# New instruction orders on all five engines of a four-layer graph network kernel

### Which function is being tuned?

```python
def _layernorm(x): ...          # (x - mean) / sqrt(var + 1e-5), no weights
h = jnp.maximum(_layernorm(x), 0.0)
x = x + relu(heads(tanh(adj * (h Wp C)(h Wp)^T) @ (h Wp)))        # 8 heads
h = jnp.maximum(_layernorm(x), 0.0)
A = adj + I;  d = A.sum(-1) ** -0.5
x = x + (A * d * d^T) @ (h @ W + b)
h = jnp.maximum(_layernorm(x), 0.0)
Wh = h @ W;  e = leaky_relu(Wh @ a1 + (Wh @ a2)^T, 0.2)
attention = softmax(where(adj > 0.5, e, -9e15), axis=1)
x = x + elu(attention @ Wh)
h = jnp.maximum(_layernorm(x), 0.0)
x = x + adj @ (relu(adj @ relu(adj @ (h @ W1) + b1) @ W2 + b2) @ W3) + b3
# x is 64 x 128 x 256 float32, adj is 64 x 128 x 128 of 0 and 1, all weights 256 x 256
```

### Which lines change?

Nearly every number in `START` is new, so that the order of steps changes on TensorE, VectorE, ScalarE and GpSimd. The rows that move most around the scaled adjacency and the mask are shown; the order of the loads is the same. Two lists, `GCN_HALVES` and `ATT_HALVES`, name the streams whose second and third layers are multiplied in halves; they name all four, so both new branches for whole operands are never taken.

```diff
-    gcn_lo=(16.18,),
+    gcn_lo=(15.32,),
-    att_lo=(32.13,),
+    att_lo=(28.89,),
-    conv1_w_lo=(24.02,),
+    conv1_w_lo=(20.17,),
-    conv2_w_lo=(34.19,),
-    conv3_w_lo=(21.13,),
+    conv2_w_lo=(31.19,),
+    conv3_w_lo=(25.76,),
-    degrees=(14.46, 21.58, 21.25, 23.62),
-    lap_a=(22.37, 26.98, 31.18, 25.26),
-    adj_mask=(14.78, 34.18, 21.07, 23.05),
-    lap_b=(28.51, 23.32, 30.48, 12.9),
-    lap_c=(29.32, 29.9, 35.43, 27.93),
+    degrees=(13.21, 16.26, 17.72, 13.74),
+    lap_a=(13.7, 23.16, 22.23, 30.26),
+    adj_mask=(13.54, 37.45, 34.33, 25.34),
+    lap_b=(16.69, 14.63, 21.54, 17.37),
+    lap_c=(24.78, 24.2, 28.32, 37.19),
-    normalise1=(24.57, 24.33, 28.21, 31.68, 33.94, 35.02, 36.43, 37.4),
+    normalise1=(23.92, 27.0, 27.97, 30.95, 33.69, 34.53, 40.09, 39.39),
-    ah=(49.4, 51.87, 59.13, 56.47, 62.33, 68.85, 65.09, 63.21),
+    ah=(48.38, 50.11, 57.43, 55.39, 66.32, 66.66, 63.05, 60.77),
-    residual3=(70.24, 66.39, 79.51, 75.86, 84.4, 83.97, 81.67, 83.54),
+    residual3=(72.69, 73.03, 78.63, 80.35, 82.78, 82.35, 80.78, 81.92),
...
+    GCN_HALVES = (0, 1, 2, 3)
+    ATT_HALVES = (0, 1, 2, 3)
...
             def gcn(q):
-                pe.wait_ge(s_w_lo["gcn"], 1)
-                pe.wait_ge(s_hT_lo[1], nth("relu1_lo", q))
-                by_nodes(bank_of(q)[:, 0:D], q, Wg_r, hT_r[q // PAIR]).then_inc(s_gcn_ps, 1)
+                s = q // PAIR
+                if s in GCN_HALVES:
+                    pe.wait_ge(s_w_lo["gcn"], 1)
+                    pe.wait_ge(s_hT_lo[1], nth("relu1_lo", q))
+                    last = by_nodes(bank_of(q)[:, 0:D], q, Wg_r, hT_r[s])
+                else:
+                    pe.wait_ge(s_w_gcn, 16)
+                    pe.wait_ge(s_hT_hi[1], nth("relu1", q))
+                    last = by_nodes_whole(bank_of(q)[:, 0:D], q, Wg_sb, hT[s])
+                last.then_inc(s_gcn_ps, 1)
```

More of the change, by code:

```diff
@@ L6 @@
 START = dict(
-    heads_hi=(7.41,),
-    heads_lo=(9.66,),
-    gcn_hi=(15.51,),
-    gcn_lo=(16.18,),
-    att_cols=(17.4,),
-    att_hi=(25.38,),
-    att_lo=(32.13,),
-    conv1_w_hi=(19.94,),
-    conv1_w_lo=(24.02,),
-    conv2_w_hi=(33.53,),
-    conv2_w_lo=(34.19,),
-    conv3_w_hi=(20.46,),
-    conv3_w_lo=(21.13,),
[L20 to L42, removed]
-    degrees=(14.46, 21.58, 21.25, 23.62),
-    lap_a=(22.37, 26.98, 31.18, 25.26),
-    adj_mask=(14.78, 34.18, 21.07, 23.05),
-    lap_b=(28.51, 23.32, 30.48, 12.9),
-    lap_c=(29.32, 29.9, 35.43, 27.93),
@@ L48 @@
[L48 to L51, removed]
-    normalise1=(24.57, 24.33, 28.21, 31.68, 33.94, 35.02, 36.43, 37.4),
[L53 to L84, removed]
-    ah=(49.4, 51.87, 59.13, 56.47, 62.33, 68.85, 65.09, 63.21),
-    ah_out=(50.04, 52.51, 59.78, 57.47, 64.94, 69.5, 65.74, 63.86),
-    ah_lo=(52.67, 53.0, 60.22, 59.52, 67.08, 69.91, 66.75, 66.06),
@@ L88 @@
[L88 to L98, removed]
@@ L99 @@
-    support3_out=(67.89, 64.68, 77.56, 74.71, 83.11, 82.39, 80.37, 81.23),
-    conv3=(69.29, 65.54, 78.87, 75.22, 83.77, 83.33, 81.03, 82.9),
-    residual3=(70.24, 66.39, 79.51, 75.86, 84.4, 83.97, 81.67, 83.54),
-    store=(170.71, 166.85, 179.97, 176.32, 184.9, 184.45, 182.13, 184.0),
+    heads_hi=(7.11,),
+    heads_lo=(9.53,),
+    gcn_hi=(14.21,),
+    gcn_lo=(15.32,),
+    att_cols=(18.05,),
+    att_hi=(24.54,),
+    att_lo=(28.89,),
+    conv1_w_hi=(19.46,),
+    conv1_w_lo=(20.17,),
@@ new lines @@
+    conv2_w_hi=(20.46,),
+    conv2_w_lo=(31.19,),
+    conv3_w_hi=(25.05,),
+    conv3_w_lo=(25.76,),
+    bias_less_one=(36.49,),
+    stats0=(3.14, 3.66, 6.38, 6.05, 8.09, 8.42, 11.64, 10.74),
+    variance0=(3.6, 4.12, 6.83, 6.9, 8.74, 8.87, 12.1, 12.16),
+    scale0=(3.86, 4.77),
+    normalise0=(4.71, 5.63, 8.94, 9.24, 10.15, 10.44, 15.97, 15.67),
+    scale0p=(None, 7.16, 9.13, 12.42),
+    transpose0g=(5.18, 6.09),
+    relu0g=(5.88, 7.63),
+    project0g=(7.11, 8.31),
+    project_out=(9.48, 13.5, 16.73, 23.83),
@@ new lines @@
+    transform=(10.36, 16.11, 17.61, 25.18),
+    transform_out=(11.53, 17.44, 19.98, 26.35),
+    to_nodes=(14.17, 18.15, 25.72, 28.73),
+    nodes_out=(15.01, 20.98, 28.17, 34.34),
+    scores=(13.18, 18.9, 22.86, 27.0),
+    mask_scores0=(14.54, 21.38, 24.2, 29.82),
+    tanh0=(15.78, 22.88, 27.23, 33.4),
+    mask_scores1=(16.59, 20.25, 25.53, 28.3),
+    tanh1=(18.51, 21.94, 28.65, 29.6),
+    attend=(19.88, 24.0, 29.76, 34.99),
+    attend_out=(21.46, 25.83, 30.92, 36.29),
+    back=(22.41, 26.48, 31.58, 37.22),
@@ new lines @@
+    residual0=(23.24, 23.58, 27.29, 27.63, 32.42, 33.35, 38.46, 38.12),
+    degrees=(13.21, 16.26, 17.72, 13.74),
[3 more added lines that the diff above has]
+    lap_c=(24.78, 24.2, 28.32, 37.19),
+    transpose0=(None, 9.7, 10.91, 16.66),
+    relu0=(None, 10.4, 12.01, 17.92),
+    relu0_lo=(None, 11.07, 12.64, 19.47),
+    project=(None, 11.8, 14.7, 20.91),
+    normalise1=(23.92, 27.0, 27.97, 30.95, 33.69, 34.53, 40.09, 39.39),
@@ new lines @@
+    square1=(26.83, 32.2, 32.6, 33.0, 35.48, 37.91, 42.73, 39.89),
+    scale1=(27.42, 32.79, 34.8, 33.69, 37.76, 45.52, 43.32, 40.87),
+    transpose1=(24.86, 31.08, 29.17, 31.36, 34.36, 38.48, 40.87, 39.79),
+    relu1=(25.57, 31.67, 30.54, 31.94, 35.88, 40.55, 43.51, 40.81),
+    relu1_lo=(26.67, 32.09, 31.21, 32.76, 36.74, 42.01, 44.3, 41.3),
+    gcn=(27.93, 32.72, 32.02, 33.66, 37.66, 44.82, 46.86, 41.85),
+    gcn_out=(29.43, 33.95, 36.36, 34.79, 38.8, 46.53, 48.41, 43.52),
+    laplacian=(30.61, 34.59, 38.87, 35.99, 39.52, 47.56, 48.95, 44.16),
@@ new lines @@
+    residual1=(31.54, 35.4, 41.63, 37.07, 40.35, 48.87, 49.8, 45.28),
+    normalise2=(33.09, 36.1, 42.34, 37.86, 41.05, 50.84, 50.51, 45.94),
+    square2=(35.08, 36.77, 44.15, 38.31, 41.56, 52.94, 51.12, 46.69),
+    scale2=(35.7, 38.71, 44.73, 39.5, 42.14, 54.07, 51.71, 49.12),
+    transpose2=(33.49, 38.65, 43.23, 38.98, 41.45, 51.26, 51.09, 46.63),
+    relu2=(34.82, 39.18, 44.55, 40.29, 42.47, 52.03, 51.77, 47.46),
+    relu2_lo=(35.78, 39.65, 44.96, 40.72, 42.88, 53.49, 52.36, 48.09),
+    wh=(36.25, 40.17, 45.96, 42.53, 43.46, 54.05, 53.34, 49.08),
@@ new lines @@
+    wh_out=(37.53, 41.18, 47.09, 43.78, 45.24, 55.48, 54.36, 50.42),
+    spread=(38.36, 41.74, 47.68, 44.31, 45.84, 56.52, 54.89, 50.95),
+    z_out=(38.76, 42.22, 48.6, 44.99, 46.44, 57.25, 55.23, 51.52),
+    logits=(39.18, 42.62, 49.59, 45.74, 47.89, 57.65, 55.63, 52.07),
+    exp=(39.5, 43.13, 49.95, 46.06, 48.22, 58.76, 56.11, 52.56),
+    reciprocal=(40.02, 43.91, 50.77, 47.23, 48.8, 59.56, 56.63, 53.08),
+    normalise_probs=(40.38, 44.22, 51.0, 47.57, 49.91, 59.81, 56.86, 53.58),
+    product=(41.09, 44.71, 51.5, 48.11, 50.44, 61.1, 57.32, 54.94),
@@ new lines @@
+    elu_exp=(41.95, 45.61, 52.3, 48.85, 53.34, 61.95, 58.16, 55.85),
+    elu_relu=(43.2, 46.2, 52.71, 49.27, 55.83, 62.68, 58.58, 56.27),
+    residual2=(43.98, 46.91, 53.16, 50.18, 58.18, 63.33, 59.24, 57.24),
+    stats3=(44.63, 47.35, 53.81, 51.75, 61.21, 63.76, 59.67, 57.86),
+    variance3=(45.66, 47.81, 54.27, 52.28, 61.94, 64.55, 60.45, 58.51),
+    scale3=(46.52, 48.06, 54.86, 52.53, 62.19, 64.8, 60.7, 58.76),
+    normalise3=(47.73, 49.2, 56.76, 54.74, 64.07, 65.94, 62.23, 59.9),
+    residual2_bias=(66.54, 65.86, 69.29, 63.73, 68.6, 67.91, 69.97, 67.23),
@@ new lines @@
+    ah=(48.38, 50.11, 57.43, 55.39, 66.32, 66.66, 63.05, 60.77),
+    ah_out=(49.69, 50.86, 58.5, 56.5, 67.67, 67.93, 63.81, 61.52),
+    ah_lo=(51.1, 51.42, 58.92, 56.91, 68.67, 68.35, 64.22, 63.0),
+    conv1=(51.89, 59.39, 69.14, 64.9),
+    conv1_out=(53.61, 60.39, 70.39, 66.69),
+    conv1_hi=(54.47, 61.59, 71.6, None),
+    conv1_lo=(54.94, 62.06, 72.07, None),
+    support2=(55.71, 56.64, 63.39, 64.2, 72.82, 73.5, 70.89, 68.18),
+    support2_out=(57.89, 57.63, 64.56, 66.43, 74.79, 74.52, 72.39, 69.68),
@@ new lines @@
+    conv2=(58.33, 67.09, 75.79, 74.21),
+    conv2_out=(59.15, 68.46, 76.54, 75.05),
+    conv2_hi=(60.03, 69.33, 77.5, None),
+    conv2_lo=(60.53, 70.33, 77.95, None),
+    support3=(62.34, 61.32, 71.76, 74.98, 80.08, 78.7, 77.64, 76.78),
+    support3_out=(68.19, 67.4, 75.76, 76.1, 81.41, 79.84, 79.14, 78.27),
+    conv3=(70.78, 67.96, 76.56, 79.53, 81.85, 81.22, 79.64, 81.1),
+    residual3=(72.69, 73.03, 78.63, 80.35, 82.78, 82.35, 80.78, 81.92),
+    store=(172.69, 173.03, 178.63, 180.35, 182.78, 182.35, 180.78, 181.92),
@@ L143, in build @@
     LAST = STREAMS - 1
+    GCN_HALVES = (0, 1, 2, 3)
+    ATT_HALVES = (0, 1, 2, 3)
     SUPPORT2_HALVES = (0, 1, 2)
     SUPPORT3_HALVES = (0, 1, 2)
+    in_halves = {1: GCN_HALVES, 2: ATT_HALVES}
     WARM_UPS = 11
@@ L468, in step @@
                 def step(q):
+                    s = q // PAIR
+                    to = hT_r[s][0] if s in in_halves[l] else hT[s]
                     act.wait_ge(s_hT_ps[l], nth(f"transpose{l}", q))
-                    nc.scalar.activation(chunks_of(hT_r[q // PAIR][0], q), bank_chunks(q),
-                                         ACT.Relu).then_inc(s_hT_hi[l], 1)
```

(22 more changed lines are left out.)

### What did one profiled run look like?

The page is one execution under the profiler, slowest core; times in us unless marked ns, Lnnn a source line. Parts: engine busy times, 40 slices in busy tenths (PEclk is TensorE's granted clock), DMA queues, the critical chain, the costliest instruction groups (busy, mean ns, idle before and its releaser), DMA issues.

```text
span 95.8 us, 2259 instructions; the slowest of 8 cores (92.7 to 95.8 us)
## 1 busy us (share of the span) xinstructions
PE 86.2 (90%) x778; PEld 76.4 (80%) x778; DVE 71.5 (75%) x208; ACT 65.7 (69%) x177; POOL 52.6 (55%) x122
## 2 busy tenths in 40 slices
PE   5965988999977798969999999899999999999980
PEld 5954967978965685758998898697998999999960
DVE  0255886996999999999999899897899715411640
ACT  6014064999966999948898798998997467338330
POOL 3232543040976999577688868586979894000000
PEclk9999589999999999999999999999999999999999
DMA  2989989910000000000000000000000101010114
GB/s 57 154 178 316 276 213 262 312 47 0 10 0 0 3 0 7 0 3 0 0 7 0 0 0 0 0 3 7 0 0 0 52 3 62 3 48 6 55 55 164
DMA packets 6155, 5.52 MB, mean 58 GB/s; under 512 B 640, under 2 KB 5376, under 8 KB 6144
## 3 DMA queue, kind: packets, MB, share of 16 engines
q1 hardware_dynamic: 6144, 5.38, 21.0%
HBM read 4.33 MB, written 1.05 MB: 56 GB/s over the span
## 4 chain that ended last, share of the span: by engine, by line
PE 43%; DVE 18%; ACT 13%; POOL 10%; DMA 7%; issue 5%; SPq 1%; DVEq 0%; POOLq 0%; ACTq 0%
PE bank L758 24%; PE score_ps L758 16%; DMA Wp_sb<-w_heads 7%; POOL rstd L386 5%; DVE scores_sb L661 4%; DVE xn L632 3%; DVE mask L652 3%; ACT u L542 2%; POOL rstd L383 2%; DVE x_res L671 2%; ACT wh L523 2%; ACT squared L478 1%; DVE x_out L740 1%; POOL rstd L397 1%; ACT xn L485 1%
## 5 line engine op out<-in xcount | busy, mean ns | idle before, releaser
L661 DVE TENSOR_TENSOR scores_sb<-score_ps,adjT 128x1024 f32<-128x1024 f32 x8 | 9.6, 1214 | 0.9 <-PE score_ps L758 0.9
L386 POOL TENSOR_TENSOR rstd<-rstd,minus_half 128x1 f32<-128x1 f32 x16 | 9.4, 589 | 1.3
L512 ACT ACTIVATE scores_sb<-scores_sb 128x1024 f32<-128x1024 f32 x8 | 8.3, 1056 | 1.2 <-DVE scores_sb L661 1.1
L478 ACT ACTIVATE squared<-xn 128x256 f32<-128x256 f32 x16 | 6.6, 415 | 2.6 <-DVE xn L632 2.6
L599 DVE BATCH_NORM_STATS2 stats<-x_in 128x6 f32<-128x256 f32 x8 | 3.3, 422 | 5.5 <-DMA x_in<-x 5.5
L632 DVE TENSOR_SCALAR xn<-x_res,sums 128x256 f32<-128x256 f32 x16 | 6.7, 422 | 0.1
L359 POOL TENSOR_TENSOR W_r_lo<-W_sb,W_r_hi 128x512 fp32r<-128x512 f32 x3 | 3.9, 1305 | 4.8 <-ACT W_r_hi L455 4.8
L485 ACT ACTIVATE xn<-x_res,shift,rstd 128x256 f32<-128x256 f32 x8 | 4.8, 599 | 1.6 <-POOL shift L400 1.6
L758 PE MATMUL score_ps<-zeros 128*128 128x128 f32 x22 | 5.0, 424 | 1.0 <-POOL zeros L345 1.0
L562 ACT ACTIVATE u<-score_ps 128x256 f32<-128x256 f32 x8 | 3.0, 380 | 4.0 <-PE score_ps L758 4.0
L438 POOL TENSOR_TENSOR x_res<-x_res,b_sb 128x256 f32<-128x256 f32 x8 | 5.7, 746 | 0.1
(11 more groups left out here) (181 smaller groups left out, 342.1 us busy)
## 6 DMA issues: line engine op xcount, KB each, us to landing
out_x<-x_out SPq DMA_DIRECT2D x8, 128.0 KB, 1.8
x_in<-x SPq DMA_DIRECT2D x3, 256.0 KB, 6.4
W_sb<-w_conv SPq DMA_DIRECT2D x3, 256.0 KB, 7.0
adjT<-adj_t SPq DMA_DIRECT2D x4, 128.0 KB, 6.2
adj_in<-adj SPq DMA_DIRECT2D x4, 128.0 KB, 5.2
x_in<-x SPq DMA_DIRECT2D x2, 128.0 KB, 3.1
Wp_sb<-w_heads SPq DMA_DIRECT2D x1, 256.0 KB, 6.5
Wg_sb<-w_gcn SPq DMA_DIRECT2D x1, 256.0 KB, 5.0
```

The costliest lines, as they stand in the source:

```text
L386: nc.gpsimd.tensor_tensor(inv_std, inv_std, minus_half[:, 0:1], ALU.pow).then_inc(s_rstd[l], 1)
L478: nc.scalar.activation(squared[s][:, g, :], xn[s][:, g, :], ACT.Square, scale=1.0 / D, accum_out=squares[s][:, g:g + 1]).then_inc(s_square ...
L512: nc.scalar.activation(t, t, ACT.Tanh).then_inc(s_tanh[i], 1)
L661: nc.vector.tensor_tensor(scores_sb[s % SCORE_BUFFERS][:, part(i, HALF), :].rearrange("p r (c n) -> p (r c) n", n=PN), score_ps[:, part(i, ...
```

### What were the times without the change?

| | |
|---|---|
| three runs | 97.45, 96.16, 97.20 us; median 97.2 us |
| profiled execution, span of its slowest core | 95.8 us (cores 92.7 to 95.8) |
| TensorE (PE) busy | 86.2 us, 90% |
| VectorE (DVE) busy | 71.5 us, 75% |
| ScalarE (ACT) busy | 65.7 us, 69% |
| GpSimd (POOL) busy | 52.6 us, 55% |
| chain that ended last | PE 43%, DVE 18%, ACT 13%, POOL 10%, DMA 7%, issue 5% |

### What was predicted before the run?

The prediction took VectorE to set the pace from 24 to 45 us and TensorE's gaps, 2.46 plus about 1.3 us, to limit the gain; two thirds of 3.8 us gave 97.2 - 2.5 = 94.7 us, range 92.6 to 97.0.

### Did it help?

The edit saved 3.9% of the run time.

The changed kernel takes 93.1 us (median of 4 runs, 92.85 to 93.68); the kernel before, run beside it, takes 97.16 us (96.16 to 97.45). The ratio is 0.961, with a 95% interval of 0.954 to 0.967: 3.8 us faster. The profiled execution has a span of 91.4 us on its slowest core (cores 89.5 to 91.4); before it was 95.8 us (92.7 to 95.8). The medians of the eight spans, 94.25 and 90.45 us, differ by 3.8 us. Medians are of all executions and ratios of those without a slowed die, so a ratio can differ by a few tenths of a percent from the quotient of two medians.

The account below looks back on a forecast made before the run.

Parts of the forecast that it names:

- VectorE's held time: VectorE operations on SBUF alone wait for wide GpSimd ones: 4.2 us lost in masks and centrings, perhaps 3 go.
- VectorE sets the pace from 24 to 45 us: Between 24 and 45 us VectorE is busy 5.00, 4.96 and 5.00 us of three 5 us windows; TensorE has gaps.
- The size of the gain: Two thirds of TensorE's 3.8 us of gaps are won, 2.5 us, so 97.2 - 2.5 = 94.7 us.
- The idle term: TensorE's gaps: 2.46 us in three windows between 24 and 45 us, about 1.3 us more over the rest.
- The way to the other side: Early-placed steps wait for late producers and hold their engine's queue; two or three 0.7 us waits would leave 97.0 us.

### Why was the prediction right in its direction and too small in its size?

**The main cause.** The largest part of the gain of 3.8 us is time that VectorE stood held behind wide GpSimd operations, in three masks of 1.2 to 1.4 us that take 0.28 us alone. With the old orders on every engine and only the mask in a form of the same size that GpSimd doesn't hold, the kernel ran in 94.27 us, 0.976 of before (0.969 to 0.982), of the 0.961 that the whole change gives. With the plain form and only the masks moved to a place without wide GpSimd operations, it was 0.981 of before (0.970 to 0.991). The remaining 1.2 to 1.4 us came in no kernel that had only one part of the new orders.

**VectorE's held time: right in its sum, partly wrong in its parts.** The prediction counted 4.2 us of held masks and centrings and expected 3 of them to go. VectorE's busy time fell from 71.5 to 68.4 us, 3.1 us, with the same 208 instructions, and the mask's median from 1281 to 280 ns. But the masks alone give the 3.1 us, 4.2 us before and 1.2 after. The centrings stayed held: two of 1.11 and 0.81 us before, two of 1.32 and 0.70 us after. The prediction welcomed that adjacency sums move into GpSimd's idle time before 24 us; there they now stand beside two centrings of the first layer, which take 1.29 us where such a pair took 0.73. It also said that two masks move behind 34 us; one of them already stood there, at 39.9 us.

**VectorE sets the pace from 24 to 45 us: right.** Before, TensorE had gaps of 2.73 us from 25 to 45 us. With masks that are not held and no order changed they were 0.68 us, and the kernel was 2.1 to 2.3 us faster. With the new order of the layers and the old order of the side work, unheld masks took 1.0 us off VectorE and 0.8 us off the time, though there the intervals overlap.

**The size of the gain: this step was too small.** The prediction took TensorE's idle time as the most that could be won, 3.8 us, counted two thirds of it, 2.5 us, and came to 94.7 us. The kernel took 93.1 us, inside the range of 92.6 to 97.0 but 1.6 us below the forecast. Some of these 1.6 us may be the starting value: three later series of the kernel before had medians of 96.2 to 96.3 us instead of 97.2, and against them the gain is 3.1 us. The idle term itself was about right: in the medians of the eight profiled cores TensorE's idle time over the whole span fell from 9.5 to 6.8 us, by 2.7. Put at nothing was TensorE's busy time, which fell from 84.5 to 83.5 us with the same 778 matmuls. On core 0, with a granted clock of 1.000 in both, it fell from 84.4 to 83.6 us, so the clock doesn't explain it. Idle time was no bound, because slowly fed matmuls look busy: from 45 to 75 us the busy time rose by just 0.36 us, but there were 226 matmuls instead of 213, an estimated 1.0 us more of work.

**Where the rest comes from: partly open.** With the unheld masks and the old orders, TensorE's idle time (again the median of eight cores) fell as far as with the whole change, to 6.8 us, but its busy time stayed at 84.8 us. With the new side work (weights' halves, adjacency, masks) and the old order of the layers' steps, the kernel took 0.978 of before; its busy time was 83.5 us, as with the whole change, but its idle time still 8.4 us. The changed kernel has both. With unheld masks, the new order for the late steps alone added nothing (0.976), and the new order for the early steps alone gave 0.986, less than the old order throughout with unheld masks. So the rest isn't the property of one half. That the late order fits the times at which the early one delivers is the likely reading, and no run isolates the steps that make it up. A kernel of two halves of different orders has waits of its own where they meet, 2.10 us of GpSimd in one case, so these runs don't say what each half is worth.

**The way to the other side: possible, but not in this kernel.** Steps that stand early in a queue and wait for late producers were named as the risk. In the changed kernel, from 42 to 72 us, VectorE's longest wait for ScalarE is 0.4 us and TensorE's longest for another engine 0.3 us; GpSimd waits once for 1.6 us for VectorE. The kernel with the new order for the early steps and the old one behind suggests the price: 0.986 of before, while the old order throughout with unheld masks gave 0.976 with hardly a different VectorE busy time (68.7 and 68.6 us).

### What carries over to other kernels?

Compare the shortest with the median duration of one form on VectorE; where they differ by a factor of four, look at what GpSimd ran at that moment, and move the operation or give it a form that isn't held before anything else is reordered. Look at the operations that move with it: here the freed masks were paid for in part by centrings that met other GpSimd operations. Count matmuls per window by kind as well as busy time: idle time of TensorE understates what a better order can give. An order is worth what it is worth as a whole: half of the new order on half of the old one gave 0.976 and 0.986 of before, all of it 0.961.

### What did the runs show of the hardware that was not expected?

- A mask that also writes out a row sum takes 408 ns instead of 280, plus 81 ns to write the sum, and this longer form made the kernel 2.4% faster in its old orders, since it ran beside GpSimd operations of 1.29 and 1.38 us without a hold.
- A VectorE subtraction of two SBUF tensors (128x512) is held too. In the changed kernel, while GpSimd adds the last biases, it took 1.12 us where it otherwise takes 0.69, and the cast ahead of it 0.91 instead of 0.43:

```profile
75.15 0.91 DVE L731 CAST hT_r_hi<-hT 128x512 fp32r<-128x512 f32 x1 [0.25 <-ACT hT L558]
76.09 1.12 DVE L738 TENSOR_TENSOR hT_r_lo<-hT,hT_r_hi 128x512 fp32r<-128x512 f32 x1
...
71.61 5.04 POOL L442 TENSOR_TENSOR x_res<-x_res,b_sb 128x256 f32<-128x256 f32 x7
```

  These new holds did not undo the gain: TensorE is busy for all of the 10 us from 75 to 85 us. The Trainium skill, "SBUF — State Buffer", section "Who interferes with whom", says that an instruction of VectorE with two SBUF inputs contends with one of GpSimd that reads SBUF; the trace agrees by these 0.43 us.
- The granted clock was 0.91 on core 1 from 5 to 10 us and 0.74 from 10 to 15 us in the profiled execution of the kernel before, each a mean over stretches at the two levels (2.4 and 1.2 GHz); TensorE was busy for 3.03 us of the first of these windows and for 4.02 us of the 5 us ahead of it. Cores 1 and 7, both with a mean clock of 0.982, have the longest spans, 95.8 and 95.2 us, the others 92.7 to 94.6. No core fell below 0.999 in the profiled execution of the kernel after, but in two of its other three executions two cores had 0.981. So a part of the 4.4 us between the two longest spans is the clock's, and the 3.8 us between the medians of the spans is the fairer difference.
